# A graph layer over 128 graphs: the turning of x moved from TensorE to VectorE, in 32 by 32 blocks of a second load

### What does this kernel compute?

```python
z_l, z_g, v = h @ W_lang.T, h @ W_grav.T, h @ W_V.T        # h is x, all (128, 512)
zn  = z_l / max(norm(z_l), 1e-8)
A_l = max(zn @ zn.T, 0) * not_eye
d2  = max(sq + sq.T - 2 * z_g @ z_g.T, 0)                  # sq = sum(z_g * z_g)
A_g = exp(-d2 / (2 * sigma**2)) * not_eye
K_l, K_g = (A * adj / max((A * adj).sum(-1), 1e-8) for A in (A_l, A_g))
K   = w * K_l + (1 - w) * K_g                              # w = sigmoid(gate_logit)
y   = layernorm(h + (K @ v) @ W_O.T)                       # eps 1e-5
```

### What was edited?

x is loaded twice. One load brings 512-byte pieces (128 features of one node) so that each band of 32 partitions holds one quarter of the features, nodes along the partitions. VectorE turns blocks of 32 by 32 in it, one operation for each graph, into xt_whole in SBUF; the features come out in another order over partitions and chunks, and the split of the weights writes theirs in the same order (`by_feature`, `by_chunk`). Both halves of x are made from xt_whole: the high halves of four graphs in one ScalarE operation, the low ones as before, one for each graph. The second load brings x in its own layout straight into y_nodes, in place of GpSimd's copy. TensorE's transposes of x, their PSUM tile's use for x, and copy_x are gone. Four small tiles go, partly into the room of wv_raw.

```diff
--- before.py
+++ after.py
...
@@ -82,7 +84,8 @@
         wvo_hi = sb("wvo_hi", [P, C, D], F32R)
         wvo_lo = sb("wvo_lo", [P, C, D], F32R)
-        x_nodes = [sb(f"x_nodes{i}", [P, GB, D]) for i in range(2)]
+        x_blocks = [sb(f"x_blocks{i}", [P, GB, J, C, Q]) for i in range(2)]
+        xt_whole = sb("xt_whole", [P, C, GB, N])
         xt_hi = [sb(f"xt_hi{i}", [P, C, GB, N], F32R) for i in range(2)]
         xt_lo = [sb(f"xt_lo{i}", [P, C, GB, N], F32R) for i in range(2)]
@@ -92,11 +95,8 @@
         v_hi = sb("v_hi", [P, GB, D], F32R)
         v_lo = sb("v_lo", [P, GB, D], F32R)
-        p_diag = sb("p_diag", [P, GB, A, N])
         p_l = sb("p_l", [P, GB, N])
         q_g = sb("q_g", [P, GB, N])
-        s_l = sb("s_l", [P, GB, N])
-        m_l = sb("m_l", [P, GB, N])
         d_g = sb("d_g", [P, GB, N])
         e_g = sb("e_g", [P, GB, N])
         edges = sb("edges", [P, A, GB, N])
...
@@ -180,16 +183,17 @@
         wot_made, wot_hi_made, wot_lo_made = sem("wot_made"), sem("wot_hi_made"), sem("wot_lo_made")
         wvo_made, wvo_hi_made, wvo_lo_made = sem("wvo_made"), sem("wvo_hi_made"), sem("wvo_lo_made")
-        x_loaded = [[sem(f"x_loaded{i}_{b}") for b in range(GB)] for i in range(2)]
+        blocks_loaded = [sem(f"blocks_loaded{i}") for i in range(2)]
+        y_loaded = [sem(f"y_loaded{i}") for i in range(2)]
         y_stored = [sem(f"y_stored{b}") for b in range(GB)]
-        xt_made, t_made, v_made, o_made = sem("xt_made"), sem("t_made"), sem("v_made"), sem("o_made")
+        x_turned, t_made, v_made, o_made = sem("x_turned"), sem("t_made"), sem("v_made"), sem("o_made")
         gram_made, turned = sem("gram_made"), sem("turned")
         xt_hi_made, xt_lo_made = sem("xt_hi_made"), sem("xt_lo_made")
         t_hi_made, t_lo_made = sem("t_hi_made"), sem("t_lo_made")
         v_hi_made, v_lo_made = sem("v_hi_made"), sem("v_lo_made")
-        x_copied, resid_made = sem("x_copied"), sem("resid_made")
+        resid_made = sem("resid_made")
         pl_copied, diag_masked, diag_made, q_made = sem("pl_copied"), sem("diag_masked"), sem("diag_made"), sem("q_made")
         square_made, root_seed, root_step = sem("square_made"), sem("root_seed"), sem("root_step")
@@ -209,8 +213,18 @@
         def by_rows(w):
             return w.rearrange("(c p) d -> p c d", p=P)
-        def x_loads(g, parity):
-
+        def by_feature(w):
+
+            return w.rearrange("p (q c i) -> p c q i", c=C, i=Q)
+
+        def by_chunk(w):
+            return w.rearrange("p (c q i) -> p c q i", c=C, i=Q)
+
+        def blocks_loads(g, parity):
+
+            return 16 * J + (g - parity) * 8 * J
+
+        def y_loads(g, parity):
             return 16 + (g - parity) * 8
         NS = NEWTON * 4
@@ -223,18 +237,26 @@
             for k in range(C):
                 sp.dma_start(wl_raw[:, k], w_lang[k * P:(k + 1) * P]).then_inc(wl_loaded[k], 16)
             sp.dma_start(wg_raw[:], by_rows(w_grav)).then_inc(wg_loaded, 16)
-            for b in range(GB):
-                sp.dma_start(x_nodes[0][:, b], x[b]).then_inc(x_loaded[0][b], 16)
+            x_rows = x.rearrange("(i r b) (j k) d -> i r k (b j) d", r=2, b=GB, k=Q)
+            x_pairs = x.rearrange("(i r b) n d -> i r n b d", r=2, b=GB)
+            y_pairs = y.rearrange("(i r b) n d -> i r b n d", r=2, b=GB)
+
+            def load_blocks(to, rows):
+
+                for q in range(J):
+                    sp.dma_start(x_blocks[to][q * Q:(q + 1) * Q].rearrange("p b j c i -> p (b j) (c i)"),
+                                 rows[:, :, q * P:(q + 1) * P]).then_inc(blocks_loaded[to], 16)
+
+            load_blocks(0, x_rows[0, 0])
             sp.dma_start(wo_raw[:], by_rows(w_o)).then_inc(wo_loaded, 16)
             sp.dma_start(wv_raw[:], by_rows(w_v)).then_inc(wv_loaded, 16)
             sp.dma_start(adj_sb[:], adj).then_inc(adj_loaded, 16)
             sp.dma_start(scalars[:, 0:1], gate_logit.partition_broadcast(P)).then_inc(gate_loaded, 16)
             sp.dma_start(scalars[:, 1:2], log_sigma.partition_broadcast(P)).then_inc(sigma_loaded, 16)
-            for b in range(GB):
-                sp.dma_start(x_nodes[1][:, b], x[GB + b]).then_inc(x_loaded[1][b], 16)
-
-            x_pairs = x.rearrange("(i q b) n d -> i q b n d", q=2, b=GB)
-            y_pairs = y.rearrange("(i q b) n d -> i q b n d", q=2, b=GB)
+            load_blocks(1, x_rows[0, 1])
+            sp.dma_start(y_nodes[0], x_pairs[0, 0]).then_inc(y_loaded[0], 16)
+            sp.wait_ge(wot_made, C)
+            sp.dma_start(y_nodes[1], x_pairs[0, 1]).then_inc(y_loaded[1], 16)
             def store(g, parity, to):
                 for b in range(GB):
@@ -256,26 +278,32 @@
                 sp.dma_start(coef_by_node,
                              coef_dram.rearrange("n v -> (n v)").partition_broadcast(P)).then_inc(coef_loaded, 16)
-            def transfers(g, parity, y_before=None, x_after=None):
+            def transfers(g, parity, y_before=None, x_again=None, x_after=None):
                 if x_after is not None:
+                    sp.wait_ge(x_turned, GB * (g + 1))
+                    load_blocks(parity, x_after)
+                if x_again is not None:
                     for b in range(GB):
-
-                        sp.wait_ge(x_copied, GB * g + b + 1)
-                        sp.dma_start(x_nodes[parity][:, b], x_after[b]).then_inc(x_loaded[parity][b], 16)
+                        sp.wait_ge(y_stored[b], 16 * (g - 1))
+                    sp.dma_start(y_nodes[parity], x_again).then_inc(y_loaded[parity], 16)
                 if g is not LAST:
                     scale_to_rows(g)
                     coef_to_rows(g)
                 if y_before is not None:
                     store(g - 1, 1 - parity, y_before)
-            transfers(0, 0, x_after=x_pairs[1, 0])
-            with sp.Fori(0, NG // 2 - 2) as pair:
-                transfers(2 * pair + 1, 1, y_before=y_pairs[pair, 0], x_after=x_pairs[pair + 1, 1])
-                transfers(2 * pair + 2, 0, y_before=y_pairs[pair, 1], x_after=x_pairs[pair + 2, 0])
-            transfers(NG - 3, 1, y_before=y_pairs[NG // 2 - 2, 0], x_after=x_pairs[NG // 2 - 1, 1])
-            transfers(NG - 2, 0, y_before=y_pairs[NG // 2 - 2, 1])
-            transfers(LAST, 1, y_before=y_pairs[NG // 2 - 1, 0])
+            transfers(0, 0, x_after=x_rows[1, 0])
+            transfers(1, 1, y_before=y_pairs[0, 0], x_after=x_rows[1, 1])
+            with sp.Fori(1, NG // 2 - 2) as pair:
+                transfers(2 * pair, 0, y_before=y_pairs[pair - 1, 1], x_again=x_pairs[pair, 0], x_after=x_rows[pair + 1, 0])
+                transfers(2 * pair + 1, 1, y_before=y_pairs[pair, 0], x_again=x_pairs[pair, 1], x_after=x_rows[pair + 1, 1])
+            transfers(NG - 4, 0, y_before=y_pairs[NG // 2 - 3, 1], x_again=x_pairs[NG // 2 - 2, 0],
+                      x_after=x_rows[NG // 2 - 1, 0])
+            transfers(NG - 3, 1, y_before=y_pairs[NG // 2 - 2, 0], x_again=x_pairs[NG // 2 - 2, 1],
+                      x_after=x_rows[NG // 2 - 1, 1])
+            transfers(NG - 2, 0, y_before=y_pairs[NG // 2 - 2, 1], x_again=x_pairs[NG // 2 - 1, 0])
+            transfers(LAST, 1, y_before=y_pairs[NG // 2 - 1, 0], x_again=x_pairs[NG // 2 - 1, 1])
             for b in range(GB):
                 if b == 0:
                     sp.wait_ge(normed, GB * LAST + 1)
@@ -293,13 +321,6 @@
                 for n, (lhsT, rhs) in enumerate(pairs):
                     last = nc.tensor.matmul(out, lhsT, rhs, start=(n == 0), stop=(n == len(pairs) - 1))
                 return last
-
-            def turn_x(g, parity, b):
-
-                pe.wait_ge(x_loaded[parity][b], x_loads(g, parity))
-                for c in range(C):
-                    last = nc.tensor.transpose(xt_ps[:, c], x_nodes[parity][:, b, c * P:(c + 1) * P], ident[:])
-                last.then_inc(xt_made, 1)
             def project(g, parity, t):
@@ -362,7 +383,7 @@
                 last.then_inc(turned, 1)
             def projects(g, parity, after_setup=False):
-                pe.wait_ge(xt_hi_made, GB * (g + 1))
+                pe.wait_ge(xt_hi_made, g + 1)
                 pe.wait_ge(xt_lo_made, GB * (g + 1))
                 for t in range(NT):
@@ -409,13 +430,9 @@
                 last.then_inc(wot_made, 1)
-            turn_x(0, 0, 0)
             pe.wait_ge(w_lo_made, 2 * C)
             for d in range(C):
                 gram_of_grav(d)
-                if d < C - 1:
-                    pe.wait_ge(xt_lo_made, d + 1)
-                    turn_x(0, 0, d + 1)
                 if d == 1:
                     pe.wait_ge(wo_loaded, 16)
                 if d in (1, 2):
@@ -446,9 +463,6 @@
                     aggregate(g, b)
             def iteration(g, parity, first=False, last=False):
-                if not last:
-                    pe.wait_ge(xt_lo_made, GB * (g + 1))
-                    turn_x(g + 1, 1 - parity, 0)
                 if not first:
                     pe.wait_ge(pl_copied, g)
...
```

(71 more changed lines are left out.)

### What does the profiler show before the change?

How to read it: one execution, slowest core, us unless ns; L and a number is a source line. 1 busy time by engine, 2 the same in 40 slices (tenths; PEclk the granted TensorE clock), 3 DMA queues, 4 the chain that set the end, 5 groups by cost and what they waited for, 6 DMA issues and landing times.

```text
span 1195.9 us, 20439 instructions
## 1 busy us (share of the span) xinstructions
PE 1178.8 (99%) x6329; PEld 1010.0 (84%) x6329; DVE 895.8 (75%) x1785; ACT 462.5 (39%) x770; POOL 483.3 (40%) x1016
## 2 busy tenths in 40 slices
PE   9999999999999999999999999999999999999995
PEld 8888888888888888888888888888888888888884
DVE  5567877777877777877777877777877777787777
ACT  4333334343334344334344234344334344334342
POOL 0134344444344444335444335434335434434432
PEclk9999999999999999999999999999999999999998
DMA  6111223221223221223231223221222231222111
GB/s 213 36 63 45 80 79 97 88 85 55 79 79 97 88 93 48 79 79 97 88 97 53 70 79 97 88 97 53 70 82 93 88 97 60 70 84 86 53 62 70
DMA packets 57326, 96.14 MB, mean 80 GB/s; under 512 B 14432, under 2 KB 14560, under 8 KB 57312
## 3 DMA queue, kind: packets, MB, share of 16 engines
q1 hardware_dynamic: 57312, 95.96, 24.8%
HBM read 62.19 MB, written 33.74 MB: 80 GB/s over the span
## 4 chain that ended last, share of the span: by engine, by line
PE 97%; DVE 2%; issue 1%; POOL 0%; ACT 0%; DVEq 0%; POOLq 0%
PE ring L294 44%; PE ring L320 10%; PE ring L322 10%; PE ring L321 9%; PE gram_ps L333 5%; PE gram_ps L334 5%; PE gram_ps L335 5%; PE xt_ps L301 5%; PE turn_ps L361 2%; PE ring L391 1%; PE gram_ps L294 0%; PE turn_ps L383 0%; DVE v_lo L645 0%; PE turn_ps L294 0%; DVE stats L842 0%
## 5 line engine op out<-in xcount | busy, mean ns | idle before, releaser
L645 DVE TENSOR_TENSOR t_lo<-ring,t_hi 128x512 fp32r<-128x512 f32 x256 | 173.3, 689 | 150.9 <-ACT t_hi L522 149.5
L294 PE MATMUL ring<-xt_hi,u_hi 128*128 128x512 f32 x640 | 249.4, 390 | 0.1
L294 PE MATMUL ring<-xt_hi,u_lo 128*128 128x512 f32 x640 | 249.1, 389 | 0.0
L294 PE MATMUL ring<-xt_lo,u_hi 128*128 128x512 f32 x640 | 249.0, 389 | 0.0
L522 ACT ACTIVATE t_hi<-ring 128x512 fp32r<-128x512 f32 x256 | 153.4, 599 | 183.5 <-PE ring L294 175.9
L320 PE MATMUL ring<-wvo_hi,xt_hi 128*128 128x512 f32 x512 | 211.5, 413 | 0.0
L522 ACT ACTIVATE v_hi<-ring 128x512 fp32r<-128x512 f32 x128 | 76.7, 599 | 326.2 <-PE ring L322 326.2
L322 PE MATMUL ring<-wvo_hi,xt_lo 128*128 128x512 f32 x512 | 200.6, 392 | 0.0
L321 PE MATMUL ring<-wvo_lo,xt_hi 128*128 128x512 f32 x512 | 199.4, 390 | 0.0
L333 PE MATMUL gram_ps<-t_hi,xt_hi 128*128 128x256 f32 x512 | 147.3, 288 | 0.1
L335 PE MATMUL gram_ps<-t_hi,xt_lo 128*128 128x256 f32 x512 | 144.7, 283 | 0.0
(11 more groups left out here) (142 smaller groups left out, 2076.2 us busy)
## 6 DMA issues: line engine op xcount, KB each, us to landing
x_nodes<-in_x SPq DMA_DIRECT2D x128, 256.0 KB, 2.8
out_y<-y_nodes SPq DMA_DIRECT2D x64, 256.0 KB, 2.0
out_y<-wo_raw SPq DMA_DIRECT2D x64, 256.0 KB, 2.0
wl_raw<-coef_dram SPq DMA_DIRECT2D x31, 512.0 KB, 3.5
wg_raw<-scale_dram SPq DMA_DIRECT2D x31, 256.0 KB, 3.7
wl_raw<-in_L_gnn_W_lang SPq DMA_DIRECT2D x4, 256.0 KB, 3.6
wg_raw<-in_L_gnn_W_grav SPq DMA_DIRECT2D x1, 1024.0 KB, 8.0
wo_raw<-in_L_gnn_W_O SPq DMA_DIRECT2D x1, 1024.0 KB, 10.1
```

The costliest lines, as they stand in the source:

```text
L294: last = nc.tensor.matmul(out, lhsT, rhs, start=(n == 0), stop=(n == len(pairs) - 1))
L645: return nc.vector.tensor_tensor(out, whole, hi.bitcast(F32), ALU.subtract)
```

### What were the times without the change?

| | |
|---|---|
| median of 3 runs | 1199.08 us (1197.8 to 1199.79) |
| the profiled execution | 1198.31 us, its span 1195.9 us |
| PE busy | 1178.8 us (99%) |
| VectorE (DVE) busy | 895.8 us (75%) |
| ScalarE (ACT) busy | 462.5 us (39%) |
| GpSimd (POOL) busy | 483.3 us (40%) |
| DMA | 57326 packets, 96.14 MB, mean 80 GB/s |
| granted clock of TensorE, mean | 0.996 of full |

### What was expected?

TensorE was taken to bound the kernel: 1199 us, less 55 for transposes, plus 65 for the stall, 1 for VectorE's tighter order and 2 at the start, gives about 1212 us, range 1175 to 1248.

### Did it help?

The edit cost 4.8% of the run time.

The changed kernel takes 1256.7 us (1253.98 to 1257.1, 4 runs) against 1198.9 us before in the same comparison: 1.0478 times as long, 95% interval 1.046 to 1.0496. The profiled execution has a span of 1255.3 us.

The account below looks back on a forecast made before the run.

Parts of the forecast that it names:

- That the change moves the limit from TensorE to VectorE: Between kt_whole and kt's split: replacement work makes TensorE stand about 2.1 us; behind that VectorE runs with hardly a gap.
- The durations ahead of kt_lo: After kt_whole: 2.4 us of transposes, 1.9 xt_hi, 0.6 kt_hi, 0.7 kt_lo, with handovers until about 628.0.
- The saving of 1.8 us a group: TensorE: sixteen transposes of x a group disappear, four taking 0.44 us; 1.8 us in each of 31 steady groups.
- the 2.1 that were forecast: TensorE's stall in each group, waiting for both halves of kt, wanted at 625.9 but done about 628.0; 65 us in all.
- By my count the last xt_lo ends near 642.7: End of VectorE's diagonal, residuals and splits: 642.7 instead of 641.6, so projections start at about 642.8 instead of 642.45.
- The forecast of +0.35 us a group: Start of the projections: about 642.8 instead of 642.45, each group 0.35 us longer, 11 us in 31.
- 11 us in the loop: 31 groups: less 55 for transposes, plus 65 for the stall, plus 1 for VectorE's tighter order make 11 us.
- the start, forecast at 2 us more: Kernel start: VectorE waits for all of the first x before the small halves of u, 2 us more.
- The transfers: priced at nothing: DMA: transfers roughly grow by a megabyte a group and may make the row scales late; priced at nothing.
- The strongest way to a faster kernel: Transposes and long ScalarE operation take a good third less, kt ready when grams end; about 1165 us; faster had chance 0.32.
- the 55 that TensorE's transposes were worth by the prediction: TensorE: the transposes of x that disappear, 1.8 us in each of 31 steady groups, 55 us in all.

Follow-up runs that it names:

- the kernel with six transposes: The changed kernel with six VectorE transposes a group instead of four, the two more into a spare tile: 1318.5 us, 1.1004 of the kernel before.

### Why was the prediction right in its direction and too small in its size?

**The main cause.** The change made the kernel 57.8 us slower (1256.7 against 1198.9) because it put work on VectorE and ScalarE into the one stretch of a group where TensorE had no slack, and because VectorE's work there now collides with GpSimd's. TensorE's own saving was real but not used: it ended up idle for 110 us instead of 17. Two causes were isolated, each with the transposes and the second load left in:

- ScalarE split all of x in one operation of 1.92 us ahead of the high half of K, and VectorE stood for 2.50 us in each group until it had that half. With the two operations of ScalarE in the other order the kernel took 1215.5 us instead of 1256.7.
- The low halves of x (the remainder of x after its rounding to fp32r) now read both operands from SBUF; before, one came from PSUM. Beside a product of GpSimd one of the four took 1.37 us instead of 0.68. The mask operation for the edges has the operands of before, but now more often runs into GpSimd's second product: 1.23 us in the mean, for 0.84 before the change. With GpSimd kept off both they took 0.69 and 0.68 us, and the kernel 1221.7 us.

With both undone it took 1168.4 us, 2.6% less than before the change. The two gains alone are 41.2 and 35.0 us, together 88.3, which is 12 more than their sum: with the order alone mended the two colliding groups were 9.4 us longer than in the changed kernel, and the mean granted clock was 0.991 for 0.995.

**That the change moves the limit from TensorE to VectorE: right.** The prediction said that the work replacing TensorE's transposes stands between kt_whole (K turned, before its split) and the split, that TensorE waits there, and that VectorE then runs with hardly a gap up to the last low half of x, which starts the projections. The trace shows both waits, 47.0 us on the low half of K and 40.7 us on the last low half of x, and nothing else new of that size.

**The durations ahead of kt_lo: right.** It estimated 0.60 us a transpose, from the pitch of other operations of that shape, and 1.9 us for the long operation of ScalarE, and so had kt_lo, the low half of K, done 6.4 us after kt_whole starts. The trace has 0.60, 1.92 and 6.27.

**The saving of 1.8 us a group: too high by 0.4.** The first four transposes of a group stood at the end of the projections, where TensorE waits anyway for the halves of t. From the start of the last matmul of the projections to the start of the first of the Gram matrices it was 0.58 us with them and is 0.54 without. So the Gram matrices don't start 0.4 us earlier, and TensorE's wait on kt_lo is 1.6 us and not the 2.1 that were forecast. This changed no total, since VectorE's stretch set the period and not TensorE's.

**The step that failed: "By my count the last xt_lo ends near 642.7".** That was 21.1 us after kt_whole starts, with every operation of VectorE at its pitch of 0.60 us. It is 22.6 us in the group read after. The forecast of +0.35 us a group became +2.05 in the mean, and 11 us in the loop became 62. Of the 1.5 us missing in that group 1.45 are the two collisions, which the count had at nothing: 0.69 us on a low half of x (1.37 for 0.68) and 0.76 on the mask operation (1.44 for 0.68; 0.56 in the mean of all). Over the run they are 37.4 us of VectorE's time, by the groups with and without them, and 35.0 of the 44.7 us by which the prediction was too low. The prediction had a collision in front of it, in the low half of K, which took 1.21 us beside GpSimd's copy, and counted only that it would go. It didn't ask which of the changed operands would now meet GpSimd, nor whether the mask operation, clean in the group that it read, was so in the others. Of the Trainium skill the page "SBUF — State Buffer", section "Who interferes with whom", says that a VectorE instruction with two SBUF inputs contends with a GpSimd instruction that reads SBUF, and that one with at most one SBUF input, outside the modes that use two ports, does not. The traces agree: xt_lo from SBUF took 1.37 us, and with it moved away the sum for d_g, with an operand from PSUM, took 0.68 beside the same product.

**What is left of the miss.** Without the collisions a group still takes 36.64 us, 0.88 more than before and not 0.35. The last xt_lo then ends 21.35 us after kt_whole, 0.25 over the count. The start of the projections before the change was read from the chain of waits as 642.45; the matmul itself starts at 642.28, so the projections came 0.17 us later than the comparison said. And from their start to the next kt_whole it takes 15.16 us, where it took 15.05. Against these 16 us in thirty groups stands the start, forecast at 2 us more and measured 2 us less. That these partly cancel is luck.

**The transfers: priced at nothing, and nothing was found.** The same bytes in pieces of 2 KB instead of 512 B gave 1260.3 us, no gain, although the DMA engines' share fell from 37.2% to 31.8%. The start, priced at 2 us, cost next to nothing: the first group is reached at about 51 us in both chains of waits (50.90 before, 51.14 after), and it is then 2 us shorter.

**The strongest way to a faster kernel: wrongly named.** It was said to need transposes and a ScalarE operation that take a third less. They took what was estimated, and the gain was to be had by their place and by the collisions. With both cured the kernel took 1168.4 us beside 1200.2 for the kernel before: 31.8 us, of the 55 that TensorE's transposes were worth by the prediction.

Open: what the second load into y_nodes, in place of GpSimd's copy, is worth by itself wasn't run, nor were the transposes on TensorE together with it. The two collisions were priced together, not each alone.

### What carries over to other kernels?

Before work is moved off the busiest engine, add up the receiving engine's queue between the two semaphores that the busiest one waits for, in its fixed order, with every wait on a third engine in it: a mean of 75% busy says nothing about that stretch. An operation whose result is wanted first goes first on each engine; swapping two calls on ScalarE gave back 41 of 58 us. When an operand moves from PSUM to SBUF, look up what GpSimd does at that moment, and when a collision is taken away, look where it went: moving one operation of VectorE out of a collision gave 2.5 us, keeping GpSimd out of the stretch gave 35.

### What did the runs show of the hardware?

- VectorE turns 128x512 float32 elements in 32 by 32 blocks in 0.68 us, one operation after another every 0.60 us, no slower than a subtraction of the same shape.
- ScalarE's copy of 128x2048 from SBUF takes 1.92 us, where 128x512 takes 0.61.
- In the kernel with six transposes TensorE waited 2.75 us in every group; around the end of that wait its clock fell to half (1.2 GHz) for 3 us, twice for 7, in 19 of 29 groups, with matmuls every 0.43 us instead of 0.23, and in ten it did not. Shorter waits did it more rarely: in the changed kernel one of 1.94 us (its group took 39.97 us for 37.81 in the mean) and none of the other waits of 1.0 to 1.9 us; with ScalarE's two operations swapped, one wait of 2.08 us was followed by the lower clock and another of 2.08 us was not. The size of a stall is not the whole of its price.
- Of two colliding operations the one that starts second is stretched, by about what is left of the first. In each of 30 groups GpSimd's product for s_scaled took 1.04 us, as it does without a low half of x beside it, and that low half, started second, 1.35 to 1.42. In one group the product ends at 664.82 us and the low half at 665.37; GpSimd's second product ends at 670.99 and the mask operation at 671.53; before the change GpSimd's copy ended at 623.65 and the low half of K at 624.20. Each time the second ends 0.54 to 0.55 us after the first. Where the mask operation was already running when GpSimd's second product began (668.60 and 669.00 us, with one low half moved), the mask operation took 0.67 us and the product 1.68 instead of 1.54 to 1.56.
